# A decoder layer on one core: the order of PE's step, the spacing of four chains, the banks of one batch's products, and the first weight groups' scales

## What was changed

- Order in a PE step: the projection of v comes ahead of the output's, then the scores, and the weighing last. ACT and DVE move the halves of v and of the weighted output accordingly.
- Chains start at slots 190, 260, 330 and 393 (before: 190, 266, 342, 389), with some slots inside a chain two to four later. The transposed x1 of batches 1 and 2 goes through `link_ps` as batch 0's does.
- The third batch's eight chunks use four banks in turn and are placed in slots of the fourth chain (417 to 453); its result is normalised at slot 465. In the last batch DVE adds x1 to h, in place of POOL.
- The first three weight groups load four rows of scales each, and PE spreads them over the 128 partitions with a matmul by a block matrix that POOL makes; DVE reads that product from PSUM.
- The second x is turned and split in step -1, and ACT issues the bias loads first.

```diff
 PER = 6
-X1_AT = [181, 193, 289, 385]
-CHAIN_AT = [190, 266, 342, 389]
+X1_AT = [184, 196, 292, 388]
+CHAIN_AT = [190, 260, 330, 393]
 STATS, RSTD, NORM = 0, 1, 4
 X1T, AMAX, SMOOTH, UNSMOOTH, SW, SX = 0, 2, 3, 5, 5, 6
-ROWS, ROWMAX, ROUND_AT, CLIP = 9, 11, 12, 14
-ROWS_W, ROWMAX_W, ROUND_W, CLIP_W = 15, 17, 18, 20
-QTURN, QT, QTURN_W, QT_W, SPREAD, SPREAD_READ = 21, 22, 24, 25, 27, 28
-MM1, DEQ1, TANH, ACTIVE, AMAX2, SMOOTH2, UNSMOOTH2, SDW, SA = 30, 32, 33, 35, 36, 37, 39, 39, 40
-ROWS2, ROWMAX2, ROUND2, CLIP2 = 43, 45, 46, 48
-QTURN2, QT2, SPREAD2, SPREAD_READ2 = 50, 51, 53, 54
-MM2, DEQ2, ADD2, STATS2, RSTD2, NORM2 = 56, 58, 59, 62, 63, 66
-X2T, X2HI, X2LO, GATE, READ, ROUTE, PLACES, ROUTE_EXP, SHARES = 68, 70, 71, 73, 75, 76, 77, 77, 79
-FFN, SCALE_AT, ADD_AT = 80, 82, 83
-STATS3, RSTD3, NORM3, STORE = 107, 108, 111, 112
-GU_NEXT, DW_NEXT = 34, 42
+ROWS, ROWMAX, ROUND_AT, CLIP = 11, 13, 14, 16
+ROWS_W, ROWMAX_W, ROUND_W, CLIP_W = 17, 19, 20, 22
+QTURN, QT, QTURN_W, QT_W, SPREAD, SPREAD_READ = 23, 24, 26, 27, 29, 30
+MM1, DEQ1, TANH, ACTIVE, AMAX2, SMOOTH2, UNSMOOTH2, SDW, SA = 32, 34, 35, 37, 38, 39, 41, 41, 42
+ROWS2, ROWMAX2, ROUND2, CLIP2 = 45, 47, 48, 50
+QTURN2, QT2, SPREAD2, SPREAD_READ2 = 53, 54, 56, 57
+MM2, DEQ2, ADD2, STATS2, RSTD2, NORM2 = 59, 61, 62, 64, 65, 68
+X2T, X2HI, X2LO, GATE, READ, ROUTE, PLACES, ROUTE_EXP, SHARES = 71, 73, 74, 77, 79, 80, 81, 81, 83
+GU_NEXT, DW_NEXT = 38, 44
 GU_FIRST, DW_FIRST = 120, 124
 XT_AT = {2: 168, 3: 183}
-END = CHAIN_AT[3] + 120
+END = CHAIN_AT[3] + 124
+FFN_AT = [[CHAIN_AT[g] + 84 + 3 * f for f in range(FS)] for g in range(2)] + [
+    [CHAIN_AT[3] + t for t in (24, 27, 33, 34, 35, 46, 47, 60)], [CHAIN_AT[3] + GATE + 1] * FS]
+SCALE_AT = [[s + 2 for s in FFN_AT[g]] for g in range(3)] + [[CHAIN_AT[3] + 86 + 2 * f for f in range(FS)]]
+ADD_AT = [[s + 1 for s in SCALE_AT[g]] for g in range(B)]
+STATS3_AT = [CHAIN_AT[0] + 111, CHAIN_AT[1] + 111, CHAIN_AT[3] + 72, CHAIN_AT[3] + 111]
+RSTD3, NORM3, STORE = 1, 4, 5
 
...
         atoms_sb, imp_sb = atoms_imp[0:ATOMS, :], atoms_imp[96:96 + EXPERTS, :]
+        block_rows = nc.alloc_sbuf_tensor_at("block_rows", [P, STAGES, 512], F32, offset=slab_at + 4 * NS)[0:4, :, :]
+        blocks = nc.alloc_sbuf_tensor_at("blocks", [P, P], F32, offset=slab_at + 4 * NS + 4 * STAGES * 512)[0:4, :]
         zeros = tenant(1, "zeros", [P, TABLE_ROWS // P])
...
         def x1t_bank(g):
-            return link_ps[:, :] if g == 0 else bank_w(g)
+            return link_ps[:, :] if g < B - 1 else bank_w(g)
 
...
 
+        first_banks = [link_ps[:, :], flat(outs[0]), flat(outs[1])]
+        spare_banks = [link_ps[:, :], flat(score), flat(ptp), o_bank[:, :]]
         def f_bank(g, f):
-            return last_banks[f] if g == B - 1 else link_ps[:, :]
+            return last_banks[f] if g == B - 1 else spare_banks[f % 4] if g == 2 else link_ps[:, :]
 
...
         w_in = [sem(f"w_in{k}") for k in range(STAGES)]
+        blocks_made, blocks_in, spread_first = sem("blocks_made"), sem("blocks_in"), sem("spread_first")
         w_made = {"dve": sem("w_made_by_dve"), "pool": sem("w_made_by_pool")}
...
                 rows = scales[g].rearrange("(k b) f -> b k f", k=KT)[:, :, pair * 256:(pair + 1) * 256]
+            if c < STAGES:
+                eng.dma_start(block_rows[:, k, :].rearrange("b (k f) -> b k f", k=2), rows).then_inc(blocks_in, 16)
             eng.dma_start(code[k][:, :].rearrange("p (k f) -> p k f", k=2), src).then_inc(w_in[k], 16)
-            for b in range(4):
+            for b in range(4) if c >= STAGES else []:
                 eng.dma_start(scal[k][b * BLK:(b + 1) * BLK, :].rearrange("p (k f) -> p k f", k=2),
...
         def wait_loaded(eng, c):
-            eng.wait_ge(w_in[c % STAGES], 80 * (c // STAGES + 1))
+            eng.wait_ge(w_in[c % STAGES], 16 + 80 * (c // STAGES))
 
...
                         load_dw(g + 2)
+                    t = s - STATS3_AT[g]
                     if g < B - 1 and t == STORE or g == B - 1 and t in (STORE, STORE + 2):
...
                     .then_inc(small_in, 16)
+            pool.memset(blocks, 1.0).then_inc(blocks_made, 1)
+            pool.wait_ge(blocks_made, 1)
+            pool.affine_select(out=blocks, in_=blocks, compare_op=ALU.is_ge, fill=0.0, base=0,
+                               pattern=[[1, P]], channel_multiplier=-BLK).then_inc(blocks_made, 1)
+            pool.wait_ge(blocks_made, 2)
+            pool.affine_select(out=blocks, in_=blocks, compare_op=ALU.is_ge, fill=0.0, base=BLK - 1,
+                               pattern=[[-1, P]], channel_multiplier=BLK).then_inc(blocks_made, 1)
             pool.memset(zeros[:, :], 0.0).then_inc(zeros_made, 1)
...
                         smooth_weights(g, 1)
-                    if t == ADD2:
+                    if t == ADD2 and g < B - 1:
                         pool.wait_ge(h_made, g + 1)
...
                     for f in range(FS):
-                        if t == ADD_AT + (3 * f if g < B - 1 else 2 * f):
+                        if s == ADD_AT[g][f]:
                             add_chunk(g, f)
+                    t = s - STATS3_AT[g]
                     if g < B - 1 and t == RSTD3:
...
                 elif g < B - 1:
-                    pe.wait_ge(gate_read, g)
+                    pe.wait_ge(dw_t_made, g + 1)
                 for k in range(KT):
...
                         pe.wait_ge(x1_made, 2)
+                    elif g < B - 1:
+                        pe.wait_ge(gate_read, g)
                 else:
...
                 pe.wait_ge(x2t_low, g + 1)
-                if g < B - 1:
-                    pe.wait_ge(dw_t_made, g + 2)
+                if g < B - 2:
+                    pe.wait_ge(x_smoothed, 2 * g + 3)
+                elif g == B - 2:
+                    pe.wait_ge(dw_t_made, B)
                 for j in range(TB):
...
                     pe.wait_ge(gate_read, g + 1)
-                    if f:
+                    if g < 2 and f:
                         pe.wait_ge(f_scaled, FS * g + f)
+                    elif g == 2 and f >= 4:
+                        pe.wait_ge(f_scaled, FS * g + f - 3)
+                elif f == 0:
+                    pe.wait_ge(f_scaled, FS * g)
                 elif f == 4:
                     pe.wait_ge(gate_read, g)
-                elif f == 5:
-                    pe.wait_ge(f_scaled, FS * g)
                 elif f == 6:
...
                     for f in range(FS):
-                        if t == (FFN + 3 * f if g < B - 1 else GATE + 1):
+                        if s == FFN_AT[g][f]:
                             chunk(g, f)
...
             turn_x(0, flat(score))
+            pe.wait_ge(blocks_made, 3)
+            pe.wait_ge(blocks_in, 16 * STAGES)
+            for c in range(STAGES):
+                pe.matmul(first_banks[c], blocks, block_rows[:, c, :], start=True, stop=True).then_inc(spread_first, 1)
             pe.wait_ge(b_in, 48)
             pe.transpose(o_bank[:, 0:3 * HEADS], brow, ident[0:3 * HEADS, 0:3 * HEADS]).then_inc(bias_turned, 1)
-            turn_x(1, flat(ptp))
             pe.wait_ge(consts, CONSTS)
-            pe.wait_ge(bias_ready, 1)
             for n in range(FIRST, STEPS + 1):
+                if n == -1:
+                    turn_x(1, flat(ptp))
                 if 0 <= n < STEPS:
...
                 tail(PER * n + 2)
+                if 0 <= n + 2 < STEPS:
+                    project_v((n + 2) // 2, n % 2)
+                tail(PER * n + 3)
                 if 0 <= n - 1:
                     project_out(n - 1)
-                tail(PER * n + 3)
+                tail(PER * n + 4)
+                if 0 <= n + 2 < STEPS:
+                    scores(n + 2)
+                tail(PER * n + 5)
                 if 0 <= n < STEPS:
                     weigh(n)
-                tail(PER * n + 4)
-                if 0 <= n + 2 < STEPS:
-                    if n + 2 == 0:
-                        pe.wait_ge(xt_low, 2)
-                    scores(n + 2)
-                tail(PER * n + 5)
-                if 0 <= n + 2 < STEPS:
-                    project_v((n + 2) // 2, n % 2)
             for s in range(PER * (STEPS + 1), END):
...
         def _(act):
-            load_group(act, 1)
             for k in range(3):
...
                               bias_rows[k].rearrange("(h f) -> h f", f=HD)).then_inc(b_in, 16)
+            load_group(act, 1)
 
...
                     for f in range(FS):
-                        if t == SCALE_AT + (3 * f if g < B - 1 else 2 * f):
+                        if s == SCALE_AT[g][f]:
                             scale_chunk(g, f)
...
             high_x(0, flat(score))
+            high(0)
+            high(1)
             act.wait_ge(bias_turned, 1)
...
             act.wait_ge(bias_ready, 1)
-            for c in range(3):
-                high(c)
-                if c == 1:
+            high(2)
+            for n in range(FIRST, STEPS + 1):
+                if n == -1:
                     high_x(1, flat(ptp))
```

(43 more changed lines are left out.)

## The computation

```python
def attention(x):                  # 16 heads of 128; weights come as codes and block scales
    w = codes * repeat(scales, 32, axis=0)      # for q, k, v and o
    q, k, v = x @ wq + bq, x @ wk + bk, x @ wv + bv
    p = softmax(q @ k.T / sqrt(128))            # per head, 256 x 256
    return (p @ v) @ wo + bo

def expert(x, gu, dw):             # one per batch; int8 with smoothing, scales from the data
    gate, up = split(smooth_quant_linear(x, gu))
    return smooth_quant_linear(silu(gate) * up, dw)

def ffn(x):                        # 8 experts, top 2, 2048 scattered weight updates
    rw, top_idx = softmax(top_k(clip(x @ gate_w.T, -50, 50), 2))
    deltas = softmax(expert_atom_weights) @ atoms
    weighted = deltas * sigmoid(importance)     # 8 x 2048
    vals = sum_k rw[k] * weighted[top_idx[k]]
    return x @ W.T + segment_sum(x[:, cols] * vals, rows)

x = layernorm(x + attention(x)); x = layernorm(x + expert(x)); x = layernorm(x + ffn(x))
```

## The kernel as it stood

| what | value |
|---|---|
| time, median of 3 runs | 533.8 us (531.34 to 537.57) |
| the profiled execution's time / its span | 526.44 us / 524.7 us |
| PE busy / its weight loads | 427.9 us (82%) / 399.6 us (76%) |
| DVE, ACT, POOL busy | 311.9, 301.7, 293.9 us |
| PE busy from 50 to 100 us, 100 to 150, 300 to 350 | 45.71, 46.40, 48.69 us |
| PE busy from 430 to 460 us, 460 to 490, 490 to 525 | 13.60, 19.56, 17.86 us |
| attention's last matmul ends | about 442 us |

### One profiled run, no edit

How to read it: one execution, slowest core, us unless ns; L and a number is a source line. 1 busy time by engine, 2 the same in 40 slices (tenths; PEclk the granted TensorE clock), 3 DMA queues, 4 the chain that set the end, 5 groups by cost and what they waited for, 6 DMA issues and landing times.

```text
span 524.7 us, 9128 instructions
## 1 busy us (share of the span) xinstructions
PE 427.9 (82%) x3121; PEld 399.6 (76%) x3121; DVE 311.9 (59%) x734; ACT 301.7 (57%) x784; POOL 293.9 (56%) x369
## 2 busy tenths in 40 slices
PE   1679998889899979889979799998799894456465
PEld 1679998889899979879879799987798783344354
DVE  1346759586676746677777466587566536433225
ACT  2256345576676689667665666767555762343221
POOL 4076244898988868465555534684736653205514
PEclk9989898999999999999989999999999999589768
DMA  7426993243534551015422400133340000000000
GB/s 178 120 67 195 184 221 105 75 94 82 122 95 131 171 159 42 1 41 100 120 82 87 87 2 1 35 115 102 75 81 8 1 0 21 1 0 0 1 20 20
DMA packets 42093, 39.96 MB, mean 76 GB/s; under 512 B 7344, under 2 KB 40568, under 8 KB 41592
## 3 DMA queue, kind: packets, MB, share of 16 engines
q1 hardware_dynamic: 38736, 37.12, 27.7%
q0 software_dynamic: 2624, 1.72, 2.1%
q10 hardware_dynamic: 688, 0.55, 0.4%
HBM read 36.15 MB, written 3.22 MB: 75 GB/s over the span
## 4 chain that ended last, share of the span: by engine, by line
PE 42%; POOL 19%; DVE 13%; ACT 12%; issue 9%; DMA 2%; SPq 1%; POOLq 0%; ACTq 0%; DVEq 0%
POOL w_lo L445 4%; POOL prob L458 4%; POOL table L468 3%; ACT prob L1011 3%; PE qk_ps L611 3%; PE link L611 3%; PE ptp L670 2%; PE qk_ps L613 2%; PE qk_ps L612 2%; PE link L613 2%; PE link L612 2%; POOL code L441 2%; PE out_ps L611 2%; PE out_ps L613 2%; PE out_ps L612 2%
## 5 line engine op out<-in xcount | busy, mean ns | idle before, releaser
L458 POOL TENSOR_SCALAR prob<-prob,rinv 128x256 f32<-128x256 f32 x128 | 71.5, 603 | 92.9 <-DVE rinv L1251 92.6
L445 POOL TENSOR_TENSOR w_lo<-code,w_hi 128x512 fp32r<-128x512 f32 x55 | 78.0, 1419 | 47.2 <-ACT w_hi L990 46.4
L611 PE MATMUL qk_ps<-xt_hi,w_hi 128*128 128x256 f32 x256 | 79.4, 310 | 15.2 <-POOL w_lo L445 7.6
L1257 DVE SCALAR_TENSOR_TENSOR qk_lo<-qk_ps,bias,qk_hi 128x256 fp32r<-128x256 f32 x128 | 55.8, 476 | 54.0 <-ACT qk_hi L1021 53.9
L613 PE MATMUL qk_ps<-xt_hi,w_lo 128*128 128x256 f32 x256 | 74.0, 289 | 0.0
L612 PE MATMUL qk_ps<-xt_lo,w_hi 128*128 128x256 f32 x256 | 73.9, 289 | 0.0
L1021 ACT ACTIVATE qk_hi<-qk_ps,bias 128x256 fp32r<-128x256 f32 x128 | 54.4, 485 | 22.9 <-PE qk_ps L613 22.5
L611 PEld LDWEIGHTS qk_ps<-xt_hi,w_hi 128*128 128x128 f32 x256 | 50.3, 196 | 18.6 <-POOL w_lo L445 9.2
L1269 DVE TENSOR_REDUCE negmax<-score 128x2 f32<-128x512 f32 x64 | 43.9, 686 | 33.3 <-PE score L613 33.0
L1011 ACT ACTIVATE prob<-score,negmax 128x256 f32<-128x256 f32 x128 | 60.5, 486 | 2.5 <-DVE negmax L1269 2.5
L1029 ACT ACTIVATE o_hi<-o_ps,bias 128x256 fp32r<-128x256 f32 x64 | 30.8, 482 | 49.9 <-PE o_ps L613 49.7
(11 more groups left out here) (292 smaller groups left out, 1327.7 us busy)
## 6 DMA issues: line engine op xcount, KB each, us to landing
code<-in_L_attn_wq_codes SPq DMA_DIRECT2D x14, 256.0 KB, 2.5
scal<-in_L_attn_wq_scales SPq DMA_DIRECT2D x56, 64.0 KB, 3.4
code<-in_L_attn_wv_codes SPq DMA_DIRECT2D x14, 256.0 KB, 2.5
scal<-in_L_attn_wv_scales SPq DMA_DIRECT2D x56, 64.0 KB, 3.2
code<-in_L_attn_wo_codes SPq DMA_DIRECT2D x14, 256.0 KB, 2.6
scal<-in_L_attn_wo_scales SPq DMA_DIRECT2D x56, 64.0 KB, 2.3
code<-in_L_attn_wk_codes SPq DMA_DIRECT2D x13, 256.0 KB, 2.5
scal<-in_L_attn_wk_scales SPq DMA_DIRECT2D x52, 64.0 KB, 3.6
```

What stands on the lines that cost most here:

```text
L445: pool.tensor_tensor(weights(c, w_lo_sb), code[c % STAGES][:, :], weights(c, w_hi_sb).bitcast(F32), ALU.subtract).then_inc(w_lo["pool"], 1)
L458: pool.tensor_scalar(prob[n % 2][:, q, :], prob[n % 2][:, q, :], rinv[n % 2][:, q:q + 1], 1.0, ALU.mult, ALU.mult).then_inc(prob_made, 1)
L611: pe.matmul(dst, lh, rh, start=start, stop=False)
L1257: dve.scalar_tensor_tensor(qk_lo[n % 2][:, m, :], qk_ps[:, m, :], bias[:, at:at + 1], qk_hi[n % 2][:, m, :].bitcast(F32), ALU.add, ALU.sub ...
```

## Expected

PE was taken to bound attention, waiting for data at the opening, with one dependent chain setting the end. 4 + 4 + 8 = 16 us off 533.8 gave 518 us, between 508 and 531.

## Measured

New time over old: 1.0073, so slower.

The changed kernel takes 535.88 us, the median of 20 runs, against 534.44 us before (20 runs). The ratio is 1.0073, with a 95% interval of 1.0048 to 1.0099. The ratios in this document are of the fast executions, and not quotients of the medians (here 1.0027). By either figure the change gained nothing, and the loss is at most 1%. The forecast was 518 us.

What follows compares the result with a forecast made beforehand.

Steps and rivals of the forecast that it cites:

- the opening: Opening: first projection at about 10 us instead of 16.10; part lost to later loads and POOL's lowering, 4 us kept.
- weighing the values last: Attention: lower operand gets about 1.4 us more to arrive; PE had waited 10.7 us for it; 4 us kept.
- the tail: After the last projection: four banks, chunks in the last chain's waits and h's adds on DVE win half of 17 us: 8 us.
- its account of attention: Attention: PE bounds, busy 45 to 48 of most 50 us; time won where POOL holds PE is waited elsewhere; 4 us kept.
- the way to 537 us: Attention rival: in-order queues put chunks or denser chains first, about 0.3 us per step, 19 us against 16; slower 0.05.

## Afterwards

### Why the prediction was wrong

The forecast was 518 us, from 534: 4 us won at the opening, 4 in attention by weighing the values last, 8 in the tail. The kernel takes 535.88 us against 534.44.

**The main cause: ACT reads the chunks of the first two batches too late.** A chunk is a product of 512 columns of the expert-mixed weights, made by PE and scaled out of PSUM by ACT. The chunks of these batches share one PSUM bank, so PE can't start one until ACT has scaled the one before. The change shifted them against the six slots of an attention step: batch 0's from slots 0 and 3 to 4 and 1, batch 1's from 4 and 1 to 2 and 5, while the scaling stayed two slots behind. ACT runs its queue in order. In slot 0 the scaling of batch 0 stands behind the high halves of the weighted values and of the turned probabilities, both of which wait for matmuls that PE does after the chunk. In one step of the changed kernel's trace ACT was idle for 3.19 us, the last 1.9 with a finished chunk in the bank, and read it 2.8 us after it was complete. PE's waits on that bank inside attention rose from 4.0 to 14.0 us: batch 0's from nothing to 5.0, batch 1's from 4.0 to 9.0. With ACT's scaling of these chunks moved one slot sooner, and nothing moved on PE, DVE or POOL, these waits were 5.7 us and the time 528.74 us in place of 535.88: 7.1 us, which turns the changed kernel from slower (ratio 1.0073) to faster than the kernel before (0.9914, interval 0.9866 to 0.9962). With the chunks themselves two slots later they were 6.8 us and the time 531.52. The spacing of the chains was the same in both runs, so it is not the cause of what they won back. It has a part in the rest: the longest single wait, 2.80 us, stands behind an ACT instruction of the third batch's chain that waits 3.09 us for DVE, and 2.3 us of it stayed with the scaling one slot sooner.

The step of the prediction that failed here is its account of attention: the sum had no term for moving these chunks, and so put it at nothing, where it cost 7.1 us. It read the waits on the shared bank only as something the change removes, and only for the third batch. In the kernel before, 4.0 us of the waits were batch 1's, in just the slots 4 and 1 to which the change moved batch 0. The prediction did name engines that run their queues in order, with chunks or denser chains ahead of attention's steps, as the way to 537 us. But it did not say which reader would stand behind what, and priced it at 0.3 us in each of 64 steps, 19 us against 16 won. What the runs show is about 7 us at the chunks of two batches, against gains that were smaller too. That 537 is near the measured 535.88 us is luck.

The Trainium skill (TensorE: Matmul & The Clock Gate, the table at its head) says that the queues of ScalarE, VectorE and GpSimd are strictly first in, first out. The trace agrees: for the last 1.9 us of its 3.19 us of idle time ACT had a ready instruction two places further on.

**Weighing the values last was to be worth 4 us: no such gain.** The prediction reasoned that two more groups of matmuls ahead of the weighing give its low operand time to arrive. The step that failed was to take a wait off PE's list and count part of it as time. The wait itself did go, all 9.1 us of it in attention. But with the new order alone on the kernel before, PE's waits in attention were 39.4 us against 37.2, and the time 536.75 us (ratio 1.0060, interval 1.0015 to 1.0106). The waits for POOL's lowering of weights grew from 7.6 to 9.1 us, since POOL was no faster; the wait of batch 0's smoothed rows for batch 1's first norm grew from 2.0 to 5.0 us (to 3.6 in the changed kernel, which also moved the rows), since the last output of a batch now comes later in its step; and one of 2.4 us, of the scores for the exponentials, was new. With the chunks two slots later the order made no clear difference (531.52 us with the new one, 532.30 with the old), and with the scaling one slot sooner the old order was ahead, 524.27 to 528.74, by medians of different sets with overlapping intervals. In no pair did the new order gain 4 us; that it costs is likely, and its size is open.

**The opening was to be worth 4 us: mis-sized.** The first projection was forecast for about 10 us and starts at 13.66, against 16.10 before: 2.4 us. The term that was left out is the spreading itself. Three matmuls of 512 float32 columns take about 1.8 us each there (the last two together 3.62 us), and they start only at 7.49 us, when the slowest of the three small loads of scale rows has come. The first weights were scaled at 9.65 us, against 9.54 before. The lead was 2.4 us at the first step's row maxima and between 0.7 and 3.8 us as far as the 15th.

**The tail was to be worth 8 us: about right in the trace, but not by the parts it credited.** The stretch of the last batch's chain that the prediction reckoned with, from the reduction of h to the low half of its transpose, went from 30.7 to 22.0 us, 8.7 us less. From the last row maxima to the end it was 6.8 us less. But the prediction credited the four banks and the new places of the third batch's chunks, and the add on VectorE in place of POOL. With all three taken back the time was 536.18 us, no different, and that stretch 23.0 us, so most of the 8.7 us stays without them. What is left of the change there is the earlier start of the third batch's chain (slot 330 for 342) and the slots moved inside the chains; neither was undone alone. The earlier start takes work out of the tail and puts it into attention, where PE was already busy for 367.1 of 404.8 us before.

**What is left.** With ACT's scaling one slot sooner and the old order of the step, the rest of the change gives 524.27 us, ratio 0.9869 (0.9785 to 0.9952). By the ratio that is 7 us below the kernel before, with 2.6 to 11.5 in its interval, and by the medians 10, of the 12 forecast for opening and tail together. So there was a gain of that kind; the two other effects, 7.1 us for the queue and a smaller, unsized one for the order, ate it.

**The clock is not the cause.** In the changed kernel's profiled execution PE had a mean granted clock of 0.51 from 230 to 237 us, nearly all of it at the level of 1.2 GHz. It fell during a wait of 3.55 us that ended at 231.4; in the kernel before, a wait of 1.99 us at the same place was followed by the full clock. The stretches around that place, of the changed kernel (us of the stretch, busy time of each engine, granted clock, DMA share):

```profile
226.00:230.00 4.00, 1.85 (x16) 1.65 (x14) 3.16 (x9) 2.91 (x9) 3.09 (x7) 1.00 0.09 16
230.00:237.00 7.00, 5.60 (x21) 4.60 (x22) 1.68 (x4) 2.74 (x6) 2.37 (x4) 0.51 0.34 115
```

and of the kernel before:

```profile
226.00:229.60 3.60, 1.58 (x12) 1.16 (x11) 1.43 (x4) 2.80 (x7) 3.24 (x9) 1.00 0.01 2
229.60:237.00 7.40, 7.40 (x61) 6.92 (x59) 6.15 (x14) 5.81 (x18) 3.25 (x4) 1.00 0.24 72
```

At half clock, and with 1.4 us of the wait in it, PE got through 21 matmuls in 7 us where it did 61 in 7.4. The Trainium skill (TensorE: Matmul & The Clock Gate, Part 1) says that a clock gate sets the array to 1.2 or 2.4 GHz by how busy PE has been recently; the trace agrees, with half the clock after the longer wait. The length of the wait alone did not decide it: in the kernel before, a wait of 1.75 us that ended at 84.85 had a lower clock behind it (0.72 from 84 to 90 us). Such falls make single executions differ. Inside attention the granted clock was 0.98 in the trace before and 0.96 in the changed kernel's, which is likely much of why the two traces are 9.0 us apart where the medians are 1.4 apart. But over the timed runs the median granted clock was 0.9295 for the changed kernel, 0.926 for the kernel before and 0.927 for the new order alone, so they don't explain the result. Nor do they explain the 7.1 us won with the scaling one slot sooner: inside attention that trace too is at 0.96.

**What stays open.** The old order was not put back on the changed kernel by itself, so what the new one costs there is not known; nor was its cost split between the first norm's later place and the rest. The chains were not moved against the chunks. Nor was the earlier start of the third batch's chain undone, so its share of the tail is what was left over and was not measured alone. The opening was not run by itself.

### What to carry to other kernels

When several engines share one software pipeline, a shift of work by a few slots is a new order in every queue: before moving a product that lives in one bank, look up what stands ahead of its reader on the other engine, and put the reader right behind the product. A wait at the head of PE's list is a gain only if what ended it is early at the next wait too; where another engine sets the pace, the same time turns up under another name. And a tail that gets shorter because its work was moved forward has to be paid for where it lands: compare the stretches of both traces between events that both have, here the row maxima of each step, before crediting any part.

### What the runs showed that was not expected

- A matmul of a 4-partition block matrix by 512 float32 columns took 1.8 us at the start of the kernel (two took 3.62 us). PE was slow in that stretch altogether: the first projections start 0.21 us apart until 21.6 us and 0.12 us apart later, though the rows give the granted clock as 1.00 in both. Spreading three groups of scales so took 5.4 us of PE, in place of twelve loads, and moved the first scaling of a group from 9.54 to 9.65 us: not sooner at all. The 2.4 us came from the order of what follows: without the second x ahead of it, DVE makes its lower half of a weight group at 12.71 us in place of 15.16.
- The steps of attention repeat closely from kernel to kernel. With batch 0's and 1's chunks two slots later, the row maxima of the steps 3 to 25 all came 2.9 to 3.0 us behind those of the changed kernel, a lag picked up at the opening. It shifted by 1 to 2.5 us at three places before the edit acts, and by 5.4 us where it acts, from 0.3 us ahead at step 47 to 5.7 ahead at step 51. So the row maxima of the steps show the place of an effect of a few microseconds that the whole time hides in its spread of 530.94 to 541.60 us.
